# A three-layer feature-interaction tower: replicated loads in 24 maps x 5 rows and a rest, and a sum's halves added by an accumulating DMA

**Profiler page.** How to read it: one execution, slowest core, us unless ns; L and a number is a source line. 1 busy time by engine, 2 the same in 40 slices (tenths; PEclk the granted TensorE clock), 3 DMA queues, 4 the chain that set the end, 5 groups by cost and what they waited for, 6 DMA issues and landing times.

```text
span 2956.4 us, 53613 instructions
## 1 busy us (share of the span) xinstructions
PE 2849.1 (96%) x19516; PEld 2814.1 (95%) x19516; DVE 2752.5 (93%) x1751; ACT 1503.8 (51%) x1880; POOL 707.1 (24%) x477
## 2 busy tenths in 40 slices
PE   2899999999999999999999999999999999999998
PEld 1799999999999999999999999999999999999996
DVE  3899999999999999999999999999999999999993
ACT  2455555555555555555555555555555555555552
POOL 1232221222321222222222222222222222222110
PEclk8899999999999999999999999999999999999999
DMA  5312222222122222222222222222212212212210
GB/s 137 95 59 79 62 73 77 63 72 80 63 70 80 63 68 84 63 67 83 63 66 84 64 64 83 65 63 85 67 62 83 69 60 85 70 58 83 76 47 15
DMA packets 217047, 210.52 MB, mean 71 GB/s; under 512 B 13915, under 2 KB 215562, under 8 KB 216925
## 3 DMA queue, kind: packets, MB, share of 16 engines
q1 hardware_dynamic: 200376, 196.52, 20.8%
q0 software_dynamic: 7520, 6.57, 1.1%
q10 hardware_dynamic: 9129, 7.13, 1.0%
HBM read 140.44 MB, written 4.20 MB: 49 GB/s over the span
## 4 chain that ended last, share of the span: by engine, by line
PE 61%; issue 12%; SPq 10%; DMA 9%; DVE 7%; POOL 1%; ACT 1%; DVEq 0%; ACTq 0%; POOLq 0%
PE acc L703 39%; PE acc L705 18%; DMA x_rep<-x_rows 8%; DVE tails L651 6%; SPq L338 4%; SPq L315 4%; PE z_ps L720 2%; SPq L301 1%; SPq L295 1%; PE hid_ps L716 1%; DVE product L646 1%; PE acc L763 0%; POOL acc_copy L405 0%; DMA raw_weights<-in_w 0%; POOL gathered L399 0%
## 5 line engine op out<-in xcount | busy, mean ns | idle before, releaser
L703 PE MATMUL acc<-weights,heads 126*128 126x400 f32 (+1 forms) x9088 | 2720.6, 366 | 83.6 <-DVE tails L651 83.6
L705 PE MATMUL acc<-weights,tails 126*128 126x200 f32 (+1 forms) x9088 | 2325.5, 256 | 0.0
L470 ACT ACTIVATE heads<-product 126x1024 fp32r<-126x1024 f32 (+2 forms) x1152 | 1207.8, 1049 | 1379.6 <-DVE product L646 768.5
L703 PEld LDWEIGHTS acc<-weights,heads 126*128 126x128 f32 (+1 forms) x9088 | 1718.5, 189 | 100.8 <-DVE tails L651 53.7
L705 PEld LDWEIGHTS acc<-weights,tails 126*128 126x128 f32 (+1 forms) x9088 | 1745.9, 192 | 0.0
L651 DVE TENSOR_TENSOR tails<-product,heads 126x1024 fp32r<-126x1024 f32 (+2 forms) x1152 | 1498.4, 1340 | 3.4 <-ACT heads L470 3.4
L646 DVE TENSOR_TENSOR product<-hid_rep,x_rep 126x2048 f32<-126x2048 f32 x512 | 1171.1, 2287 | 120.6 <-DMA x_rep<-x_rows 51.1
L405 POOL TENSOR_TENSOR acc_copy<-acc_copy 128x400 f32<-128x400 f32 x192 | 312.0, 1625 | 2133.1 <-ACT acc_copy L476 2087.5
L399 POOL DMA_INDIRECT gathered<-in_table,rows_now x150 | 270.4, 1803 | 22.6 <-issue 11.5
L476 ACT ACTIVATE acc_copy<-acc 128x800 f32<-128x800 f32 x192 | 158.8, 827 | 14.6 <-PE acc L705 8.9
L646 DVE TENSOR_TENSOR product<-x_pairs 121x1792 f32<-121x1792 f32 x64 | 129.6, 2025 | 23.0 <-DMA x_pairs<-x_rows 23.0
(11 more groups left out here) (26 smaller groups left out, 98.7 us busy)
## 6 DMA issues: line engine op xcount, KB each, us to landing
x_rep<-x_rows SPq DMA_DIRECT2D x512, 125.0 KB
hid_rep<-hid SPq DMA_DIRECT2D x512, 125.0 KB
x_pairs<-x_rows SPq DMA_DIRECT2D x192, 280.0 KB
x_pairs<-x_rows SPq DMA_DIRECT2D x64, 120.0 KB
raw_weights<-in_w ACTq DMA_DIRECT2D x12, 492.2 KB
gathered<-in_table,rows_now POOLq DMA_INDIRECT x150, 3.2
x_rows<-gathered POOLq DMA_DIRECT2D x30, 80.0 KB, 2.4
x_rows<-gathered POOLq DMA_DIRECT2D x30, 48.0 KB, 2.1
```

The source lines that it names most:

```text
L470: act.activation(heads[0:rows, ring % HEADS_RING, 0:tiles, :], product[0:rows, ring % PRODUCT_RING, 0:tiles, :], ACT.Copy).then_inc(heads_ ...
L703: nc.tensor.matmul(acc[:, at.parity, c, 0:2 * LAYER], heads[0:rows, ring % HEADS_RING, k, cols], w, start=(q == 0 and k == 0), stop=False)
L705: last = nc.tensor.matmul(acc[:, at.parity, c, LAYER:2 * LAYER], tails[0:rows, ring % PRODUCT_RING, k, cols], w[:, 0:LAYER], start=False, ...
```

**Old kernel.**

| what | value |
|---|---|
| time, median of 3 runs | 2957.88 us (2956.0 to 2958.03) |
| profiled execution: its time, its span | 2958.33 us, 2956.4 us |
| busy: TensorE matmul, VectorE, ScalarE, GpSimd | 96%, 93%, 51%, 24% of the span |
| granted TensorE clock, mean | 0.99 |
| packets of the sync engine's DMA queue | 200376, 196.52 MB, 20.8% of the time of 16 DMA engines |
| chain of waits: TensorE, issue, sync queue, DMA, VectorE | 61%, 12%, 10%, 9%, 7% |
| GpSimd's additions | 192, 312.0 us busy, mean 1625 ns |
| 1000 to 2000 us: TensorE matmul, VectorE busy | 991.47 us, 965.53 us |

**Computes.**

```python
e = jnp.stack([tbl_0[ids[:, 0]], tbl_1[ids[:, 1]],
...
h = inputs                                  # (512, 40, 32)
for i, (W, bias) in enumerate(params):      # W: (200, maps * 40); maps = 40, 100, 100
    x = jnp.einsum('bhd,bmd->bhmd', h, inputs).reshape(B, -1, D)
    y = jax.nn.relu(jnp.einsum('oi,bid->bod', W, x) + bias[None, :, None])
    if i != n_layers - 1:
        h, direct = jnp.split(y, 2, axis=1)
    else:
        direct = y
    outs.append(direct)
z = jnp.concatenate(outs, axis=1).sum(-1)
...
h = jnp.concatenate([z, dense_ctx], axis=1)
h = jnp.maximum(h @ W_top1 + b_top1, 0.0)
h = jnp.maximum(h @ W_top2 + b_top2, 0.0)
y = h @ W_top3
```

**Change tried.** The loads of `hid_rep` (25 maps, each to 5 rows) and `x_rep` (5 fields, repeated 25 times) are each divided: one DMA writes the first 24 x 5 = 120 rows, and the other 5 rows come with a DMA of their own, one per group of 25 maps for `hid_rep` and one per half (four tiles) for `x_rep`. So a `hid_rep` load has 8 DMAs where it had 4, and a half of `x_rep` has 5 where it had 4. In layer 0 the 120 rows are ordered 40 x 3 where they were 3 x 40, and the weights are laid out to match. The addition of the two halves of `acc_copy` becomes a DMA on GpSimd's queue from SBUF to SBUF that adds onto what is there; ahead of it stands an addition of one element that carries a wait.

```diff
--- before.py
+++ after.py
@@ -52,6 +52,8 @@
 
 HID_IN, FLD_IN = 25, 5
 HID_OUT, FLD_OUT = HALF // HID_IN, FIELDS // FLD_IN
+HID_MAIN = HID_IN - 1
+MAIN = HID_MAIN * FLD_IN
 PAIRS = HID_IN * FLD_IN
 TILES = HID_OUT * FLD_OUT
 GROUP = 4
@@ -170,6 +172,7 @@
         rows_ready = sem("rows_ready")
         rows_copied = sem("rows_copied")
         taker_set = sem("taker_set")
+        waits_taken = sem("waits_taken")
         x_gathered = sem("x_gathered")
         first_gathered = sem("first_gathered")
         x_stored = sem("x_stored")
@@ -199,6 +202,8 @@
         out_stored = sem("out_stored")
 
         PAIR_DMAS = 1 + SHIFTS
+        X_REP_DMAS = 1 + GROUP
+        HID_DMAS = 2 * HID_OUT
         CONSTS = 7
         GATHERS, STORES = 16 * FLD_DMA, 16 * 2
 
@@ -293,12 +298,12 @@
             def load_pairs(duo, parity):
 
                 sp.dma_start(x_pairs[0:PAIRS0, 0, :],
-                             block_rows(duo, parity, 0, FIELDS).unsqueeze(0).to_broadcast([SHIFTS, FIELDS, COLS])).then_inc(pairs_loaded, 16)
+                             block_rows(duo, parity, 0, FIELDS).unsqueeze(1).to_broadcast([FIELDS, SHIFTS, COLS])).then_inc(pairs_loaded, 16)
                 for j in range(SHIFTS):
                     rows = block_rows(duo, parity, j, FIELDS)
                     shifted = bass.AP(tensor=rows.tensor, offset=rows.offset,
                                       ap=[[2 * COLS, FIELDS], [SHIFTS * 2 * COLS, TILES0], [1, COLS]])
-                    sp.dma_start(x_pairs[j * FIELDS:(j + 1) * FIELDS, 1:1 + TILES0, :], shifted).then_inc(pairs_loaded, 16)
+                    sp.dma_start(x_pairs[j:PAIRS0:SHIFTS, 1:1 + TILES0, :], shifted).then_inc(pairs_loaded, 16)
 
             sp.dma_start(rows_all[:, :, :], ids).then_inc(ids_loaded, 16)
             sp.dma_start(starts_sb[:, :], table_starts).then_inc(ids_loaded, 16)
@@ -310,10 +315,15 @@
                 sp.dma_start(dst, src).then_inc(consts_loaded, 16)
 
             def load_x_rep(duo, parity, half):
+                groups = slice(half * GROUP, (half + 1) * GROUP)
                 for g in reversed(range(half * GROUP, (half + 1) * GROUP)):
                     fields = block_rows(duo, parity, g * FLD_IN, FLD_IN)
-                    sp.dma_start(x_rep[0:PAIRS, parity, g, :],
-                                 fields.unsqueeze(0).to_broadcast([HID_IN, FLD_IN, COLS])).then_inc(x_rep_loaded[parity][half], 16)
+                    sp.dma_start(x_rep[0:MAIN, parity, g, :],
+                                 fields.unsqueeze(0).to_broadcast([HID_MAIN, FLD_IN, COLS])).then_inc(x_rep_loaded[parity][half], 16)
+                rows = block_rows(duo, parity, half * GROUP * FLD_IN, FIELDS // FLD_HALVES)
+                by_field = bass.AP(tensor=rows.tensor, offset=rows.offset,
+                                   ap=[[2 * COLS, FLD_IN], [FLD_IN * 2 * COLS, GROUP], [1, COLS]])
+                sp.dma_start(x_rep[MAIN:PAIRS, parity, groups, :], by_field).then_inc(x_rep_loaded[parity][half], 16)
 
 
             def store(duo):
@@ -334,9 +344,10 @@
 
             def load_hid(n):
                 for g in range(HID_OUT):
-                    maps = hid[n][g * HID_IN:(g + 1) * HID_IN, :]
-                    sp.dma_start(hid_rep[n][0:PAIRS, g, :],
-                                 maps.unsqueeze(1).to_broadcast([HID_IN, FLD_IN, COLS])).then_inc(hid_loaded[n], 16)
+                    for rows, first, maps in ((slice(0, MAIN), 0, HID_MAIN), (slice(MAIN, PAIRS), HID_MAIN, 1)):
+                        at = g * HID_IN + first
+                        sp.dma_start(hid_rep[n][rows, g, :],
+                                     hid[n][at:at + maps, :].unsqueeze(1).to_broadcast([maps, FLD_IN, COLS])).then_inc(hid_loaded[n], 16)
 
             def step(i, odd, duo=None):
                 l0, l1, l2 = (where(layer, i, odd) for layer in range(3))
@@ -402,8 +413,11 @@
             def add(s):
 
                 pool.wait_ge(acc_copied, s + 1)
-                pool.tensor_tensor(acc_copy[:, :, 0:LAYER], acc_copy[:, :, 0:LAYER], acc_copy[:, :, LAYER:2 * LAYER],
-                                   ALU.add).then_inc(y_summed, 1)
+
+                above_zero(pool, waits_taken, s)
+                pool.tensor_tensor(wait_taker[:, 1:2], wait_taker[:, 0:1], wait_taker[:, 0:1], ALU.add).then_inc(waits_taken, 1)
+                pool.dma_start(acc_copy[:, :, 0:LAYER], acc_copy[:, :, LAYER:2 * LAYER],
+                               accum_op=ALU.add).then_inc(y_summed, 16)
 
             pool.memset(wait_taker[:, :], 0.0).then_inc(taker_set, 1)
             pool.wait_ge(taker_set, 1)
@@ -476,7 +490,7 @@
                 act.activation(acc_copy[:, :, :], acc[:, at.parity, :, 0:2 * LAYER], ACT.Copy).then_inc(acc_copied, 1)
 
             def relu(layer, at, b):
-                act.wait_ge(y_summed, at.slot + 1)
+                act.wait_ge(y_summed, (at.slot + 1) * 16)
                 above_zero(act, y_turned, at.slot)
                 act.activation(y_relu[:, :, :], acc_copy[:, :, 0:LAYER], ACT.Relu).then_inc(y_relued, 1)
 
@@ -485,7 +499,7 @@
                 act.wait_ge(y_turned, at.slot + 1)
                 cols = slice(b * BLOCK, (b + 1) * BLOCK) if isinstance(b, int) else bass.ds(b * BLOCK, BLOCK)
                 if layer < 2:
-                    above_zero(act, hid_loaded[layer], b * (16 * HID_OUT))
+                    above_zero(act, hid_loaded[layer], b * (16 * HID_DMAS))
                     act.activation(hid[layer][:, :], hid_ps[0:HALF, layer, 0:COLS], ACT.Copy).then_inc(hid_copied[layer], 1)
                     act.activation(z_t[:, layer, cols], z_ps[0:HALF, at.parity, 0:BLOCK], ACT.Copy).then_inc(z_copied, 1)
                 else:
@@ -633,12 +647,12 @@
                 else:
                     half, hid_block = q // HID_OUT, q % HID_OUT
                     if q == 0:
-                        dve.wait_ge(hid_loaded[layer - 1], (b + 1) * (16 * HID_OUT))
+                        dve.wait_ge(hid_loaded[layer - 1], (b + 1) * (16 * HID_DMAS))
                     if hid_block == 0 and layer == 1:
                         if isinstance(b, int):
-                            dve.wait_ge(x_rep_loaded[parity][half], (b // 2 + 1) * (16 * GROUP))
+                            dve.wait_ge(x_rep_loaded[parity][half], (b // 2 + 1) * (16 * X_REP_DMAS))
                         else:
-                            dve.wait_ge(x_rep_loaded[parity][half], (b - parity + 2) * (8 * GROUP))
+                            dve.wait_ge(x_rep_loaded[parity][half], (b - parity + 2) * (8 * X_REP_DMAS))
                     shape = [rows, 2, GROUP, COLS]
                     first = hid_rep[layer - 1][0:rows, hid_block:hid_block + 2, :].unsqueeze(2).to_broadcast(shape)
                     second = x_rep[0:rows, parity, half * GROUP:(half + 1) * GROUP, :].unsqueeze(1).to_broadcast(shape)
@@ -805,11 +819,11 @@
     w = arr("L0_rec_W0").reshape(LAYER, FIELDS, FIELDS)
     w0a = np.zeros((PAIRS0 + 1, TILES0, LAYER), w.dtype)
     w0b = np.zeros((PAIRS0 + 1, TILES0, LAYER), w.dtype)
-    w0a[:PAIRS0] = w[:, i, m].transpose(1, 2, 3, 0).reshape(PAIRS0, TILES0, LAYER)
+    w0a[:PAIRS0] = w[:, i, m].transpose(2, 1, 3, 0).reshape(PAIRS0, TILES0, LAYER)
     w0a[PAIRS0, 0] = arr("L0_rec_b0")
-    w0b[:PAIRS0] = w[:, m, i].transpose(1, 2, 3, 0).reshape(PAIRS0, TILES0, LAYER)
-    w0b[0:FIELDS, 0] = 0
-    w0b[PAIRS0 - FIELDS:PAIRS0, TILES0 - 1] = 0
+    w0b[:PAIRS0] = w[:, m, i].transpose(2, 1, 3, 0).reshape(PAIRS0, TILES0, LAYER)
+    w0b[0:PAIRS0:SHIFTS, 0] = 0
+    w0b[SHIFTS - 1:PAIRS0:SHIFTS, TILES0 - 1] = 0
     batch = arr("ids").shape[0]
 
     ids = arr("ids").reshape(batch // DUO, DUO, FLD_DMA, FLD_PART).transpose(3, 1, 0, 2)
```

**Predicted.** The prediction took TensorE to set the steady pace, idling only where DVE's tails come late. From 2,958 us it took 23 for the steady part and added 8 for start and end: 2,943 us, range 2,920 to 2,985 us.

**Outcome.** Faster: a run takes 1.6% less time than it did.

| | before | after |
|---|---|---|
| time, median | 2957.95 us | 2907.84 us (2906.01 to 2911.09) |
| ratio | | 0.9836, 95% interval 0.9824 to 0.9848 |
| span of the profiled execution | 2956.4 us | 2905.5 us |
| granted TensorE clock, mean | 0.99 | 0.993 |
| GpSimd's addition, or its one-element instruction and DMA issue | 312.0 us | 106.8 and 175.8 us |

The kernel became 50 us faster, 1.64%. The forecast was 2943 us, with 2920 us as its lower bound.

A forecast was written before the change was run, and what follows sets the result against it.

The forecast's parts named there:

- the 37 us that a faster VectorE could give back at most: Steady part: TensorE idles about 0.6 us a block for late DVE tails, in some 62 blocks; 37 us at most.
- The step on the steady gain: Steady part: x_rep wait mostly goes, the 0.86 us stretch of tails goes; 20 to 25 us got back, -23 in the sum.
- The step on start and end: Start and end: some four additions exposed, 3 to 4 us each less faster loads; about +8 us.
- The step on latency: Addition to relu: 5 to 6 us in all, relu 2 to 3 us later, absorbed by idle ScalarE and products already made.
- The step on the loads: Large loads: 24 maps should spread over more DMA engines than 25 and land sooner; x_rep wait should mostly go.
- the road to a slower kernel: Transfer queues behind loads, lands some 8 us after issue; TensorE loses about 0.5 us in 190 slots: 3,050 us; slower 0.25.

**Why the prediction was wrong.**

The measured 2907.84 us lie 12 us under the range of 2920 to 2985. The direction was right, and so was the 37 us that a faster VectorE could give back at most; the sum of -23 for the steady part and +8 for start and end should have been -38 and -12.

**The main cause.** GpSimd's additions, running beside VectorE's subtractions, made VectorE late, and TensorE stalled 0.6 us in each block for it. With the additions left out of the kernel before and nothing else changed, the time fell from 2954.99 to 2914.91 us, 40 of the 50 us. That the relu came sooner there is not what did it: the kernel after, in which the relu comes later than before, has the same steady pace, 43.55 us a block. A pair of tails takes 2.35 us alone and 3.21 us beside an addition of 1.4 us, up to three times a block. The Trainium skill, "GPSIMD Engine Reference", section "Specifications", names such contention on the SBUF interfaces the two engines share, for VectorE instructions with two SBUF inputs; the subtraction has two, and the trace agrees with 0.86 us a pair.

**The step on the steady gain: right ceiling, wrong split.** The prediction put the most that TensorE could get back at 37 us and counted 20 to 25, because it took the wait for `x_rep` and the stretched tails as two causes that each had to be cured. The wait had no share. With only the loads changed it vanished from the trace, and TensorE stalled as before (13.5 us in 1,000 against 14.2); with only the additions left out it grew from 22.0 to 31.9 us in 1,000, and TensorE never stalled. VectorE's own waits show why. It makes a product only when TensorE has used an older group, so it can be ahead by a few buffers and no more. In the kernel before its products waited 22.0 us for `x_rep` and 9.6 us for TensorE in 1,000 us; with only the loads changed they waited 30.8 us, for TensorE alone. The wait for `x_rep` had stood where VectorE would have waited anyway. Then the stretched pair came, and TensorE ran out of tails. A sum over the block does not show this: VectorE had 42.65 us of work in a block with the stretch (2317.85 us over 54.3 blocks), less than the 43.55 us that TensorE needs, and TensorE stalled all the same; without the stretch it has 40.3. All 38 us came back.

**The step on start and end: wrong sign.** It charged +8 us for exposed additions. The kernel after without any addition took 2904.98 us, so the transfer's latency costs some 3 us, which is within the noise of the two comparisons. And it took the faster loads only as a small discount on those additions, where they outweigh them: the start is a queue of loads, and the second layer 0 product waits for `x_pairs`, whose loads stand behind 1 MB of `x_rep`. With the new loads and the old addition this product came at 44.40 us instead of 57.75 and the kernel took 2944.78 us, 11.7 less than before.

**The step on latency: held, but only for this combination.** It put the accumulating transfer at 5 to 6 us with the small instruction ahead of it, which the idle time absorbs. In the kernel after it is 4.25 us in one slot of a block and 5.97 us in another from the start of the small instruction to the relu (1502.69 to 1506.94 and 1526.89 to 1532.86 in the timeline), and in the steady part TensorE never waits for it. The small instruction was taken at 1.35 us and measured 0.56 on average. But with the loads as before, the same transfer made the kernel 156 us slower, 3112.44 us: once a block it meets the `hid_rep` and `x_rep` loads, and there it takes 5.98 us from first packet to last instead of 3.39, and TensorE stalls 1.8 us for the relu. This is near the road to a slower kernel that the prediction named at 3050 us, with 0.5 us lost in every slot; it was 1.8 us in one slot of three. It left out that the other half of the change is what closes this road, and that behind such a stall the clock may be at its lower level for some 3 us: this was so for 31 of 51 stalls, and the clock records put it at about 1.1 us a block.

**The step on the loads: right, with the number to explain it.** It said that 24 maps spread over more DMA engines than 25. Before, five or six packets of the loads were under way in 399 of 1,000 us and more than six in 127; after, 75 and 325 us. Only the count of maps changed to 23, and one packet was under way in 741 of 1,000 us and the kernel took 6607.97 us. The Trainium skill, "DMA: Bandwidth & Descriptors", section "Why a DMA increments its semaphore by 16 and not by 1", states that a DMA goes over the largest number of engines up to 16 that divides the slowest dimension of both sides: 5 for 25 maps onto 125 rows, 12 for 24 onto 120, and 1 for 23 onto 115. The packets at once agree with all three: before, 5 at once was the most frequent count (278 us of 1,000); after, 7 to 12 were under way for 300 us; and with 23 maps it was one.

**What it left out: the order of layer 0's rows.** It read as a mere relayout. With rows of 3 x 40 again, the kernel took 2935.0 us, 27 us more than with 40 x 3. By the rule just named from the Trainium skill, the load that repeats the 40 rows goes over 3 engines as 3 x 40 and over 10 as 40 x 3. The packet records agree: from 1200 to 2200 us that load mostly begins with 3 packets under way at once as 3 x 40, and reaches 10 as 40 x 3. In the kernel with 3 x 40 the longest third of the accumulating transfers took 4.32 us instead of 3.39, though the `x_rep` and `hid_rep` loads were in 24 maps, and TensorE again waited for the relu in some blocks. That it was the 3 x 40 load itself that held the transfer up was not tried apart from the other three loads of `x_pairs`, whose rows in SBUF were moved with it.

So the change is not a sum of parts: the loads alone gave 12 us, the accumulating DMA alone cost 156 us, and both together gave 50 us. In the steady part the accumulating DMA gives all of the gain, and it loses about four times as much if the loads do not leave the DMA engines free for it; the loads give only the start's 12 us by themselves.

**What to carry to other kernels.**

Two delays of one engine do not add to a stall; ask which of them is left when the other is gone, and take each out alone to see. Comparing that engine's work in a period with the period's length is not enough: here 42.65 us of work in 43.55 us still made TensorE stall, because one pair took 0.86 us too long when VectorE was ahead by only a few buffers. Before work is moved from an engine to a DMA, look at what is in the DMA engines at that moment and over how few of them it is spread: here the same transfer was worth 37 us with the new loads (2944.78 us without it, 2907.84 with it) and cost 156 with the old. And when a load replicates rows, the factors of its counts decide its speed more than its size: 24 + 1 beats 25, and 23 + 2 more than doubled the time.

**What the runs showed of the hardware.**

- A DMA of 200 KB that adds from SBUF to SBUF takes 1.4 us from first packet to last when no load is beside it, and 3.4 to 6.0 us in the median beside loads. The soonest relu that waited for one in the block shown began 3.75 us after its issue (1503.19 to 1506.94). GpSimd spends 0.92 us on the issue and does not slow VectorE in it: a pair of tails beside it took 2.35 us.
- A GpSimd addition suffers as well: the median was 1.42 us, but one at 142 us, while VectorE ran without a gap, took 8.47 us. The shortest took 1.03 us. One that began at 1534.85 us, while a product ran to 1535.34, ended at 1536.26, and the tails behind the product took 0.86 us longer. It looks as if the two engines took turns, but no run tested that.
- With the accumulating DMA and the old loads, TensorE stalled 51 times from 300 to 2700 us for the relu, 1.2 to 2.3 us each in a stream otherwise without gaps. Behind 31 of these stalls the granted clock was at its lower level, mostly for 3.4 us; behind the others it stayed at 1.00. In the kernel before, TensorE's matmuls stalled up to 0.7 us at a time, and the granted clock of these 2,400 us is 1.00.
